# The value bias of graph layer two: summed by TensorE, copied out by ScalarE

## The diff under test

The bias of the values is split into a high and a low part in one row each of the two halves of the buffer that held the experts' first weights, with a row of ones beside them. For each tile TensorE adds two matmuls of one row by the bias parts into the bank, so a tile takes eight. ScalarE copies the bank to SBUF and frees it. The places in the order of the work change as well: VectorE runs `lows(2)` right after `lows(1)`, and ScalarE has the value copies between its other steps.

```diff
+        unit_row, bias_v = w1[0][0:1, 0, 0, 0:P], [part[0:1, 1, 0, :] for part in w1]
 ...
 # TensorE
-                def product(weights, a, bank):
+                def value_sums(a, bank):
                     rows = slice(a * P, (a + 1) * P)
-                    return split_products(pe, bank, [...])
+                    split_products(pe, bank, [...], last=False)
+                    pe.matmul(bank, unit_row, bias_v[0], start=False, stop=False)
+                    return pe.matmul(bank, unit_row, bias_v[1], start=False, stop=True)
 ...
-                        product(w_v, a, v_banks[a % 2][:, 0:D]).then_inc(v_sum, 1)
+                        value_sums(a, v_banks[a % 2][:, 0:D]).then_inc(v_sum, 1)
 ...
-                pe.wait_ge(qkv_lows, 3)
+                pe.wait_ge(qkv_lows, 4)
 ...
 # ScalarE
+                act.wait_ge(hidden_sum, TILES * KB)
+                high_part(act, unit_row, ones[0:1, :]).then_inc(qkv_highs, 1)
+                high_part(act, bias_v[0], w.bias_rows[0:1, :]).then_inc(qkv_highs, 1)
 ...
+                def values(b):
+                    if b == 0:
+                        act.wait_ge(ones_set, 1)
+                    if b >= V_BUFS:
+                        act.wait_ge(rows_out[b % V_BUFS], 16 * (b // V_BUFS))
+                    for q in range(SUB):
+                        a = b * SUB + q
+                        act.wait_ge(v_sum, a + 1)
+                        sums = v_banks[a % 2][:, 0:D].rearrange("p (h o) -> p h o", h=H)
+                        act.activation(v[b % V_BUFS][:, q, :, 0:O], sums, ACT.Copy).then_inc(v_ready, 1)
 ...
                 highs(1)
+                values(0)
                 highs(2)
+                values(1)
+                values(2)
                 second_norm(3)
+                highs(3)
                 second_norm(4)
-                highs(3)
                 highs(4)
+                values(3)
+                values(4)
 ...
 # VectorE
+                def bias_low():
+                    dve.wait_ge(qkv_highs, 5)
+                    low_part(dve, bias_v[1], w.bias_rows[0:1, :], bias_v[0]).then_inc(qkv_lows, 1)
 ...
-                def values(b):
-                    bias_v = w.bias_rows[:, :].rearrange("p (h o) -> p h o", h=H)
-                    if b >= V_BUFS:
-                        dve.wait_ge(rows_out[b % V_BUFS], 16 * (b // V_BUFS))
-                    for q in range(SUB):
-                        ...
-                        dve.tensor_tensor(v[b % V_BUFS][:, q, :, 0:O], sums, bias_v, ALU.add).then_inc(v_ready, 1)
 ...
                 offsets(0, std2_ready, shift2_ready)
+                bias_low()
                 combine(2)
 ...
                 lows(1)
-                dve.wait_ge(ones_set, 1)
-                values(0)
+                lows(2)
                 combine(3)
                 norm(3)
-                lows(2)
-                values(1)
                 combine(4)
                 norm(4)
-                values(2)
                 lows(3)
                 lows(4)
-                values(3)
-                values(4)
                 products(0)
```

More of the change, by code:

```diff
@@ L1738, in turn_rows @@
                         t.then_inc(turned2, 1)
-                def product(weights, a, bank):
+                def value_sums(a, bank):
                     rows = slice(a * P, (a + 1) * P)
-                    return split_products(pe, bank, [((w.xt[0][:, kb, rows], w.xt[1][:, kb, rows]), (weights[0][:, kb, :], weights[1][:, kb, :])) for kb in range(KB)])
+                    split_products(pe, bank, [((w.xt[0][:, kb, rows], w.xt[1][:, kb, rows]), (w_v[0][:, kb, :], w_v[1][:, kb, :])) for kb in range(KB)], last=False)
+                    pe.matmul(bank, unit_row, bias_v[0], start=False, stop=False)
+                    return pe.matmul(bank, unit_row, bias_v[1], start=False, stop=True)
                 def values(b):
@@ L2137, in lows @@
                         low_part(dve, w.xt[1][:, kb, cols], turn_banks[(b * KB + kb) % 3][:, :], w.xt[0][:, kb, cols]).then_inc(xt_lows, 1)
-                def values(b):
-                    bias_v = w.bias_rows[:, :].rearrange("p (h o) -> p h o", h=H)
-                    if b >= V_BUFS:
-                        dve.wait_ge(rows_out[b % V_BUFS], 16 * (b // V_BUFS))
-                    for q in range(SUB):
-                        a = b * SUB + q
-                        dve.wait_ge(v_sum, a + 1)
-                        sums = v_banks[a % 2][:, 0:D].rearrange("p (h o) -> p h o", h=H)
-                        dve.tensor_tensor(v[b % V_BUFS][:, q, :, 0:O], sums, bias_v, ALU.add).then_inc(v_ready, 1)
                 def products(b):
```

## What the kernel has to compute

```python
Qh = (x @ Wq + bq).reshape(N, NUM_HEADS, HEAD_DIM)
Kh = (x @ Wk + bk).reshape(N, NUM_HEADS, HEAD_DIM)
Vh = (x @ Wv + bv).reshape(N, NUM_HEADS, HEAD_DIM)
s = jnp.einsum('nhc,nhc->nh', Qh, Kh) / jnp.sqrt(jnp.float32(HEAD_DIM))
...
msg = Vh[src] * a[:, :, None]
```

## Where the time went without the edit

| | before |
|---|---|
| median of 3 runs | 2276.19 us (2268.86 to 2285.55) |
| profiled execution, own time | 2276.09 us |
| its span | 2274.4 us |
| mean granted TensorE clock | 0.847 |
| busy TensorE / VectorE / ScalarE / GpSimd | 70% / 72% / 37% / 64% |
| additions of the value bias on VectorE | 20, between 1092.9 and 1127.1 us |

### Profiler output for the unedited kernel

One profiled execution on the slowest core, in us unless ns is written; L12 is line 12 of the kernel. 1 busy time (PEld: TensorE's weight loads), 2 busy tenths in 40 slices (PEclk: granted clock), 3 DMA queues, 4 the chain that ended last, 5 costly groups with the idle time before them and its releaser, 6 DMA issues. The chain is left out here.

```text
span 2274.4 us, 38547 instructions
## 1 busy us (share of the span) xinstructions
PE 1596.1 (70%) x9983; PEld 1288.3 (57%) x9983; DVE 1645.4 (72%) x2687; ACT 834.9 (37%) x2138; POOL 1447.4 (64%) x1557
## 2 busy tenths in 40 slices
PE   4599136888765665578669998025788899659498
PEld 4477024666544443478657777024566676447387
DVE  7688834899755556677528888976688898585766
ACT  4366110000000001567313433044576777434554
POOL 4677777777777775618367777777777777600050
PEclk9699566999978787589779999567899999879699
DMA  5646654666433334345344667654666665320101
GB/s 165 221 124 223 197 156 135 209 218 198 141 108 106 106 107 140 116 145 174 127 160 128 195 197 254 211 173 130 207 218 204 216 221 180 96 92 1 47 10 37
DMA packets 132988, 346.47 MB, mean 152 GB/s; under 512 B 39881, under 2 KB 66521, under 8 KB 119347
## 3 DMA queue, kind: packets, MB, share of 16 engines
q0 software_dynamic: 66144, 180.94, 27.5%
q1 hardware_dynamic: 63407, 158.51, 19.9%
q10 hardware_dynamic: 3364, 6.16, 0.8%
HBM read 262.24 MB, written 83.28 MB: 152 GB/s over the span
## 5 line engine op out<-in xcount | busy, mean ns | idle before, releaser
L1355 DVE TENSOR_TENSOR ms_msg<-e_ring,ms_ps_w 128x1040 f32<-128x1040 f32 (+1 forms) x352 | 436.3, 1239 | 313.5 <-SPq L1280 308.7
L1374 PE MATMUL ms_ps_m<-ms_msg,ms_pick 128*128 128x260 f32 x1408 | 408.6, 448 | 198.6 <-DVE ms_msg L1355 118.0
L893 POOL DMA_INDIRECT e_ring<-table,e_index x465 | 440.1, 946 | 141.5 <-issue 138.3
L1374 PEld LDWEIGHTS ms_ps_m<-ms_msg,ms_pick 128*128 128x128 f32 x1408 | 303.6, 224 | 303.5 <-issue 250.0
L1374 PE MATMUL ms_ps_m<-ms_msg,all_xn 128*128 128x272 f32 x1408 | 365.5, 421 | 90.7 <-issue 72.5
L893 POOL DMA_INDIRECT e_ring<-table,l_index x369 | 351.9, 954 | 114.4 <-issue 110.6
L1374 PEld LDWEIGHTS ms_ps_m<-ms_msg,all_xn 128*128 128x128 f32 x1408 | 275.8, 203 | 180.2 <-issue 124.5
L935 POOL DMA_INDIRECT w_staged<-table,l_stage_index x256 | 263.0, 1027 | 87.1 <-issue 60.1
L768 PE MATMUL sc_ps_e<-sc_keys,sc_hot 125*128 125x100 bf16 (+1 forms) x3840 | 291.5, 230 | 20.4 <-DVE all_xn L713 16.6
L768 PEld LDWEIGHTS sc_ps_e<-sc_keys,sc_hot 125*128 125x128 bf16 x3840 | 256.3, 98 | 67.3 <-DVE all_xn L713 23.9
L670 ACT ACTIVATE sc_rows<-sc_ps_b 125x512 bf16<-125x512 f32 x320 | 173.2, 595 | 229.9 <-PE sc_ps_b L756 188.8
(11 more groups left out here) (515 smaller groups left out, 2722.4 us busy)
## 6 DMA issues: line engine op xcount, KB each, us to landing
ahead<-w_staged SPq DMA_DIRECT2D x32, 1056.0 KB, 4.5
e_ring<-ahead SPq DMA_DIRECT2D x32, 1056.0 KB
ahead<-e_ring SPq DMA_DIRECT2D x20, 1040.0 KB, 4.4
e_ring<-ahead SPq DMA_DIRECT2D x20, 1040.0 KB, 5.0
e_ring<-table,e_index POOLq DMA_INDIRECT x465, 2.8
all_acc<-ahead SPq DMA_DIRECT2D x27, 256.0 KB, 2.7
ahead<-all_acc SPq DMA_DIRECT2D x27, 256.0 KB, 2.0
e_ring<-table,l_index POOLq DMA_INDIRECT x369, 2.8
```

The source lines that it names most:

```text
L893: pool.indirect_dma_start(out=g.ring[:, slot * QUAD + i // GT, i % GT, :], out_offset=None, in_=s.table[:, :], in_offset=bass.IndirectOffs ...
L1355: dve.tensor_tensor(msg[:, b, :, 0:R].rearrange("p t (h o) -> p t h o", h=H), ring[:, bass.ds(slot, 1), :, :].rearrange("p a t (h o) -> p ...
L1374: mm = pe.matmul(ps_m[b][:, 0:W], pick[:, b, t, :], msg[:, b, t, :], start=t == 0, stop=t == GT - 1)
```

## On the chip

The edit cost 0.59% of the run time.

| | before | after |
|---|---|---|
| median of 20 runs each | 2279.26 us (2268.32 to 2288.20) | 2289.89 us (2283.17 to 2304.36) |
| ratio after/before | | 1.0059, 95% interval 1.0043 to 1.0074 |
| profiled execution, own time | 2276.09 us | 2294.12 us |
| its span | 2274.4 us | 2292.4 us |
| first value product to first query product | 36.66 us | 58.53 us |

The change made the kernel slower by 0.59%, about 13 us (the two medians differ by 10.6 us); the forecast was 2 us faster, and the median lies above its range, which ended at 2283 us. The profiled execution is one of the slower ones, 4 us over the median, so there is a second trace (the last experiment). In the profiled execution the value stage is 21.9 us longer and the queries 1.9 us, but the whole span only 18.0 us: some of the loss comes back behind them.

A forecast was written before the change was run, and what follows sets the result against it. TensorE was taken to bound the value stage, the gain being an earlier query start: 4.8 - 1.9 - 1.3 leaves about 2 us off 2276. Predicted 2274 us, 8 times in 10 between 2265 and 2283.

The forecast's parts named there:

- the price of the added products: Second-layer values: 40 more TensorE products cost 4.8 to 8.8 us, mostly in gaps; 16 stay on the path, 1.9 us.
- starting the last blocks at 1.2 GHz: TensorE, idle while the last norms are made, runs about 13 products of the last blocks slowly, 1.3 us.
- That TensorE carries this stage to its end: Second-layer values, about 1089 to 1126.5 us: TensorE, not a transfer, sets the end; the unchanged queries start right after.
- What is removed: Value stage: TensorE's 11.6 us in three waits for VectorE's bias additions, and VectorE's 9.2 us waiting for sums.
- The sum of about 2 us gained: Value stage: last transposes end 4 to 5 us earlier; 4.8 - 1.9 - 1.3 leaves about 2 us.
- VectorE's low parts of block 2: Now ahead of block 3's combination, they wait for block 0's values, a transpose and ScalarE: estimated 3 us.
- The strongest way to the other side: ScalarE's strict order holds the last two norms behind value copies; last transposes gain nothing; about 2280 us, no chance given.
- only the runs' own spread would decide: A 38 us stage can't reach 1% of 2276 unless a transfer far behind shifts; within 1%: 0.95.

The follow-up runs named there:

- the last experiment: The changed kernel run again unaltered, for a second trace: 2288.72 us, value stage 51.61 us.

## Review

### Why the prediction was wrong

The main cause of the measured loss of 0.59% (about 13 us) is the shape of the two bias products of a tile: they use one row of TensorE among products that use 128. With the same products at 128 rows, and nothing else altered, the kernel took 2271.8 us against 2276.6 for the kernel before run beside it, ratio 0.9982 (0.9960 to 1.0003), and the stage from the first value product to the first query product took 34.5 us, against 58.5 and 51.6 in two traces of the changed kernel and 36.7 before. With the one-row products alone put into the kernel before, in its old order, it took 2287.5 us, ratio 1.0052.

The step that failed is the price of the added products. The prediction said: 40 more products, 0.12 us apart at 2.4 GHz and about 0.22 at 1.2 GHz, 4.8 to 8.8 us in all, of which 1.9 us stay on the path. It priced them as more of the neighbours. At full height that is about right: they cost 1.3 us of the stage, by one trace with them and one without. With one row, two more terms came in:

- Gaps. Going to one row and back, TensorE starts the next product 0.34 to 0.38 us after the last, four times a tile, where 0.21 is usual at 1.2 GHz. The first product after each change is shown as long as one before which TensorE was made to wait for its own last product (0.58 us at 1.2 GHz, 0.38 and 0.39 at 2.4 GHz), so the pipeline seems to empty. A tile takes 2.30 us at 1.2 GHz instead of 1.71, and 1.34 at 2.4 GHz instead of 0.96: 12 or 8 us for 20 tiles. With full-height products and TensorE made to wait for itself at the same places, a tile took 1.60 us at 2.4 GHz and the kernel 2285.2 us, ratio 1.0050; so gaps by themselves can cost this much.
- Clock. The prediction allowed 1.3 us for starting the last blocks at 1.2 GHz. In the first trace the clock stayed there through 29.2 and 18.4 us in which TensorE counts as busy without a break. That stage is 24.1 us longer than the full-height one, all of it in the two stretches of value tiles, as the pause between them is equally long (10.95 and 10.89 us): 20 x 0.59 = 11.8 us are gaps, and the other 12.3 us are what the lower clock takes. In a second trace of the changed kernel the clock was up for about 10 us and the stage 7 us shorter.

The other steps:

- That TensorE carries this stage to its end, and that the queries only follow: right. The first query product moved from 1126.5 to 1146.6 us, and the scores with it.
- What is removed: right. TensorE's 11.6 us of waits for VectorE are gone, and it waits for no bank any more. With full-height products 7.7 us of waits for the normalized rows of the last blocks stand in their place, so only a part of the 11.6 us is gained.
- The sum of about 2 us gained, from last transposes 4 to 5 us earlier less 3.2 us for added products and low clock: it fits the kernel with full-height products, by one trace of each. The last two blocks of values started 25.5 us into the stage instead of 30.2, so 4.7 us earlier, and took 9.0 us instead of 6.5; the stage is 2.2 us shorter (34.46 against 36.66). But the kernel's time can't be told from that of before by the interval. In the changed kernel's first trace the last two blocks started 40.2 us into the stage and took 18.4 us.
- VectorE's low parts of block 2 put ahead of the combination of block 3, at an estimated 3 us: it waited 4.1 us there at full height, and 7.9 us with the slow tiles.
- The strongest way to the other side was that ScalarE's order holds back the last norms. VectorE did wait 11.7 us for ScalarE there, but only because eight slow tiles came first: with full-height products the same wait in the same order was 1.1 us. So the last transposes did gain nothing, as that way had it, but the order alone doesn't do this: it follows from the slow tiles.
- That only the runs' own spread would decide, since the stage is 38 us long: this made the range too narrow. The time did stay within 1%, but a stage can grow by more than half of itself when an engine's rate changes.

Left open: by what the clock's rise is held back. Larger gaps at full height did not keep it down (it rose 6.6 and 3.9 us after the first product). Between full products, those of one or 64 rows went with a low clock for 18 us or more in five stretches (33.8 us with two short waits in it, 29.2, and three of 18.4 us), but not in two others, where it rose after 12.4 us (one row) and 2.5 us (64 rows). These are single traces of six kernels and a second trace of one; that the low products cause the low clock is therefore likely and not shown for every stretch. The split between gaps and clock over many runs was not measured either.

### What to carry to other kernels

A small product put among large ones on TensorE is not priced by its columns: look at how many rows it uses. If it must go in between, pad it to the height of its neighbours; here 128 rows of 1/128 times a bias that was on all partitions anyway add up to the same bias without a gap. That takes the loss away; whether the change then gains anything is not shown (ratio 0.9982, interval up to 1.0003). And when moving work to an engine that carries the stage, read its start-to-start times and its granted clock in the trace, since TensorE's busy time hides both. The time of its weight loads hides less: 23.80 of 29.20 us in the changed kernel's first three blocks, 14.36 of 14.57 us with full-height products.

### What the runs showed of the hardware

- A change of height between products of 256 columns, to one row and back, costs TensorE 0.59 us at 1.2 GHz and 0.38 us at 2.4 GHz (2.30 against 1.71 and 1.34 against 0.96 us a tile). For 64 rows a tile at 2.4 GHz takes as long as for one (1.33 and 1.34 us). The Trainium skill, page "TensorEngine Tiling (Array Packing)", section "Key Properties", says that changing the tiling mode drains TensorE. The trace agrees, with the 0.35, 0.38, 0.34 and 0.38 us between starts where 0.21 is usual, if a product of 64 rows or one counts as another mode, which the trace doesn't name.
- In the changed kernel TensorE was counted busy for 29.20 of 29.20 us with a granted clock of 0.50, and for 18.4 us at 0.50 in both of its traces. With 64-row products the last 18.37 us went the same way. With full-height products it rose to 2.4 GHz 4.2 and 2.8 us after the first product of a stretch. Once up, it stayed up through 10 us of tiles with one-row products (clock 0.99 in the changed kernel's second trace, 1.00 with one-row products in the old order). The Trainium skill, page "TensorE: Matmul & The Clock Gate", section "What's actually happening", says that the default state is throttled and that activity releases the throttle. The 29.20 us of unbroken busy time at 1.2 GHz differ from that if busy time is taken for activity; here the measurement decides.
